# Attention and ternary FFN block: new order of the front end, bias spread by TensorE, row additions as accumulating transfers

**Profiler page.** The page is one execution under the profiler, slowest core; times in us unless marked ns, Lnnn a source line. Parts: engine busy times, 40 slices in busy tenths (PEclk is TensorE's granted clock), DMA queues, the critical chain, the costliest instruction groups (busy, mean ns, idle before and its releaser), DMA issues.

```text
span 93.8 us, 1115 instructions; the slowest of 8 cores (87.4 to 93.8 us)
## 1 busy us (share of the span) xinstructions
PE 81.9 (87%) x372; PEld 65.7 (70%) x372; DVE 67.8 (72%) x128; ACT 44.3 (47%) x76; POOL 42.7 (46%) x48
## 2 busy tenths in 40 slices
PE   5758999928999999999579999999999999999900
PEld 5625444315787778887468898889998889999800
DVE  0000299998999985869999999986568688975560
ACT  5000026992815474253408989436044989422220
POOL 1000004288319008869990551873943955044330
PEclk9999999986588888888888888888888888888888
DMA  1699999999720000000000000000000000006211
GB/s 48 97 246 163 259 335 350 242 234 279 189 52 0 0 7 0 3 0 0 0 0 0 0 0 3 7 0 0 0 3 0 0 0 0 0 7 247 86 59 56
DMA packets 5302, 6.97 MB, mean 74 GB/s; under 512 B 816, under 2 KB 4272, under 8 KB 5296
## 3 DMA queue, kind: packets, MB, share of 16 engines
q1 hardware_dynamic: 5296, 6.90, 27.6%
HBM read 5.85 MB, written 1.05 MB: 73 GB/s over the span
## 4 chain that ended last, share of the span: by engine, by line
PE 48%; DVE 16%; POOL 12%; issue 9%; DMA 8%; SPq 3%; POOLq 1%; DVEq 0%
PE ps L253 46%; DMA bqk_rows<-bqk 8%; POOL k_tok L787 5%; DVE w1q L651 4%; DVE xs L682 3%; DVE qk_max L580 3%; POOL xs L790 3%; SPq L208 3%; DVE qk_pre L575 3%; POOL qk_pre L774 2%; DVE qk_pre L584 1%; POOL rstd L813 1%; PE ps L333 1%; PE ps L302 1%; POOLq L41 1%
## 5 line engine op out<-in xcount | busy, mean ns | idle before, releaser
L253 PE MATMUL ps<-wqk,xt 128*128 128x512 f32 (+1 forms) x40 | 16.0, 541 | 1.9 <-DMA xt<-x_t 1.6
L253 PE MATMUL ps<-w2q,h_hi 128*128 128x256 f32 x64 | 17.3, 306 | 0.0
L253 PE MATMUL ps<-w2q,h_lo 128*128 128x256 f32 x64 | 17.2, 305 | 0.0
L774 POOL TENSOR_TENSOR qk_pre<-qk_pre,qk_max 128x512 f32<-128x512 f32 x5 | 5.3, 1058 | 21.4 <-DVE qk_max L580 21.4
L253 PEld LDWEIGHTS ps<-w2q,h_hi 128*128 128x128 f32 x64 | 14.1, 220 | 0.1
L253 PEld LDWEIGHTS ps<-w2q,h_lo 128*128 128x128 f32 x64 | 14.1, 220 | 0.1
L575 DVE TENSOR_TENSOR qk_pre<-ps,bqk_rows 128x512 f32<-128x512 f32 x8 | 5.5, 684 | 11.6 <-DMA bqk_rows<-bqk 11.2
L821 POOL TENSOR_TENSOR h_lo<-h_full,h_hi 128x512 fp32r<-128x512 f32 x7 | 10.2, 1454 | 8.1 <-ACT h_full L521 6.1
L253 PEld LDWEIGHTS ps<-wqk,xt 128*128 128x128 f32 x40 | 7.7, 202 | 8.7 <-issue 5.8
L253 PE MATMUL ps<-x_hi,w1q 128*128 128x512 f32 x32 | 11.5, 454 | 1.7 <-DVE thr L640 1.7
L520 ACT ACTIVATE h_hi<-ps,b_col 128x512 fp32r<-128x512 f32 x12 | 8.4, 703 | 9.3 <-PE ps L253 9.2
(11 more groups left out here) (65 smaller groups left out, 132.2 us busy)
## 6 DMA issues: line engine op xcount, KB each, us to landing
w<-w_t SPq DMA_DIRECT2D x4, 512.0 KB, 11.9
xs<-x SPq DMA_DIRECT2D x2, 512.0 KB, 12.1
xt<-x_t SPq DMA_DIRECT2D x1, 512.0 KB, 9.1
out<-res SPq DMA_DIRECT2D x1, 512.0 KB, 3.0
out<-res SPq DMA_DIRECT2D x4, 128.0 KB, 1.8
wqk<-wqk_t SPq DMA_DIRECT2D x2, 128.0 KB, 3.5
xt<-x_t SPq DMA_DIRECT2D x2, 128.0 KB, 3.7
wqk<-wqk_t SPq DMA_DIRECT2D x1, 256.0 KB, 4.9
```

The costliest lines, as they stand in the source:

```text
L253: return nc.tensor.matmul(dst, lhs, rhs, start=start, stop=stop)
L774: nc.gpsimd.tensor_tensor(heads(qk_pre[:, j, :]), heads(qk_pre[:, j, :]), qk_max[:, j, :].unsqueeze(2).to_broadcast([P, 2 * HEADS, HD]), A ...
```

**Timings so far.**

| what | value |
|---|---|
| median of 3 runs | 92.39 us (91.72 to 95.05) |
| span of the profiled execution | 93.8 us (slowest of 8 cores, 87.4 to 93.8) |
| time of the profiled execution itself | not given apart from its span |
| TensorE busy | 81.9 us, 87% |
| VectorE busy | 67.8 us, 72% |
| ScalarE busy | 44.3 us, 47% |
| GpSimd busy | 42.7 us, 46% |
| granted TensorE clock, median of die 0 / die 1 | 0.951 / 0.890 |

**Computes.**

```python
# x: (16, 512, 256), 16 heads of 16
q, k, v = x @ Wq.T + bq, x @ Wk.T + bk, x @ Wv.T + bv        # split in heads
qe = exp(q - max(q, head)); ke = exp(k - max(k, head))       # max over the head's 16
kv = einsum('bhsd,bhse->bhde', ke, v); k_sum = sum(ke, tokens)
y = einsum('bhqd,bhde->bhqe', qe, kv) / (qe . k_sum + 1e-6)
x = layernorm(x + y @ Wo.T + bo)
ternary(W) = clip(round(W / (mean(abs(W)) + 1e-5)), -1, 1)   # W1: (1024, 256), W2: (256, 1024)
h = relu(x @ ternary(W1).T + b1)
x = layernorm(x + h @ ternary(W2).T + b2)
```

**Modification.**

- Loads are laid out on the host as they lie in SBUF and come in fewer transfers. The first two hold the q/k weights and half of the first batch's x for one half c each (384 KB each). ScalarE's queue loads the small constants.
- The q/k bias comes as one row of 2 KB; TensorE spreads it over the partitions with a product with ones, and ScalarE copies it out. Before, a transfer of 256 KB did that.
- All subtractions of the maximum run on GpSimd (before: three of eight on VectorE).
- The second batch's attention products stand beside the first batch's, ahead of all of FFN1; TensorE's, VectorE's and ScalarE's orders are changed to match. VectorE now also makes the high part of odd chunks in batch 0.
- The additions of bo and b2 become transfers from SBUF to SBUF with an accumulating add, issued by GpSimd, into the tile of x itself.
- The threshold of a weight matrix is one operation on VectorE instead of two, as TensorE adds both halves' sums. The epsilon of the layernorms is put in with a third group in the statistics instead of by an operation of its own.

```diff
-WARM_UP = 6
+WARM_UP = 5
...
-        def shifted_by_pool(b, j):
-            return int(j % 2 == 1 or (b, j) == (1, 2))
         def high_by_dve(b, f):
-            return f % 2 if b == 1 else 0
+            return f % 2
         def low_by_pool(b, f):
-            return int(f % 2 == 1 and f < NF - 1 or (b, f) == (0, NF - 2))
+            return int(f % 2 == 1 and f < NF - 1)
         def up_to(choice, engine, b, last, per):
             return sum(choice(bb, i) == engine for bb in range(NB) for i in range(per) if (bb, i) <= (b, last))
+        def w_part(w, i, half):
+            if i == 0:
+                return w[:, :, half * F // 2:(half + 1) * F // 2]
+            return w[:, half * NF // 2:(half + 1) * NF // 2, :]
...
-            wqk_src = wqk_t.rearrange("(c p) n -> p c n", p=P)
-            xt_src = [x_t[b].rearrange("(c p) t -> p c t", p=P) for b in range(NB)]
-            w1_src = w1_t.rearrange("(c p) n -> p c n", p=P)
-            w2_src = w2_t.rearrange("(c p) n -> p c n", p=P)
             for c in range(ND):
-                load(wqk[:, c, 0:D], wqk_src[:, c, 0:D], s_w[f"wq{c}"])
-                load(xt[0][:, c, 0:S // 2], xt_src[0][:, c, 0:S // 2], s_xt[c])
-            load(wqk[:, :, D:2 * D], wqk_src[:, :, D:2 * D], s_w["wk"])
-            load(xt[0][:, :, S // 2:S], xt_src[0][:, :, S // 2:S], s_xt_rest)
-            load(bqk_rows[:, :], bqk.to_broadcast([P, 2 * D]), s_w["bqk"])
-            load(xt[1][:, :, :], xt_src[1], s_xt_second)
-            for c in range(2):
-                load(w1[:, c, :], w1_src[:, c, :], s_w[f"w1_{c}"])
+                load(lead_sb[:, c, :], lead[:, c, :], s_lead[c])
+            load(xt_rest[:, :, :], x_rest, s_xt_rest)
+            load(xt_second[:, :, :], x_second, s_xt_second)
...
+            load(w1[:, 0, :], w1_t[:, 0, :], s_w["w1_0"])
             load(xs[0][:, :, :], x[0].rearrange("(p j) c -> p j c", j=NJ), s_x[0])
-            load(wv[:, :, :], wv_t.rearrange("(c p) n -> p c n", p=P), s_w["wv"])
-            load(bv_col[:, :], bv, s_w["bv"])
-            load(mask[:, :], mask_c, s_w["mask"])
-            load(ident[:, :], ident_c, s_w["ident"])
+            load(w1[:, 1, :], w1_t[:, 1, :], s_w["w1_1"])
+            load(wvo[:, :, :, :], wvo_t, s_w["wvo"])
+            for half in range(2):
+                rows = slice(half * NF // 2, (half + 1) * NF // 2)
+                load(w2[:, rows, :], w2_t[:, rows, :], s_w[f"w2_{half}"])
             load(xs[1][:, :, :], x[1].rearrange("(p j) c -> p j c", j=NJ), s_x[1])
...
-            def qk_part(b, j, c, cols=slice(0, 2 * D)):
-                return mm(ps[:, QK[b][j], cols], xt[b][:, c, j * P:(j + 1) * P], wqk[:, c, cols], c == 0, c == ND - 1)
+            def x_cols(b, j, c):
+                if b == 1:
+                    return xt_second[:, c, j * P:(j + 1) * P]
+                if j < NJ // 2:
+                    return lead_sb[:, c, 2 * D + j * P:2 * D + (j + 1) * P]
+                return xt_rest[:, c, (j - NJ // 2) * P:(j - NJ // 2 + 1) * P]
+            def qk_part(b, j, c):
+                if b == 1 and j == NJ - 1 and c == 0:
+                    pe.wait_ge(bias_ready, 1)
+                part = mm(ps[:, QK[b][j], :], x_cols(b, j, c), lead_sb[:, c, 0:2 * D], c == 0, c == ND - 1)
+                if c == ND - 1:
+                    part.then_inc(qk_done, 1)
             def k_total(b):
                 pe.wait_ge(k_tok_ready, (NJ - 1) * (b + 1))
                 mm(ps[:, KV[b], 0:D], ones[:, :], k_tok[:, :], True, True).then_inc(ksum_done, 1)
-            def g_half(b, c, tiles=range(NJ)):
-                pe.wait_ge(exp_done, NJ * b + NJ)
+            def g_half(b, c):
...
             def q_transpose(b):
-                pe.wait_ge(s_w["ident"], 16)
-                if b == 0:
-                    pe.wait_ge(qk_added, NJ)
-                else:
-                    pe.wait_ge(x1lo_ready, ND * b)
+                pe.wait_ge(s_w["consts"], 16)
+                pe.wait_ge(thr_done, b + 1)
...
             def weight_total(i):
                 pe.wait_ge(w_abs, 2 * i + 2)
-                if i == 0:
-                    pe.wait_ge(qk_added, NJ + 3)
-                else:
-                    pe.wait_ge(qt_ready, ND)
-                mm(ps[:, GAMMA[i], 0:2], ones[:, :], wsum[:, i, :], True, True).then_inc(w_total, 1)
+                pe.wait_ge(qk_added, (NJ, NB * NJ)[i])
+                for c in range(2):
+                    last = mm(ps[:, GAMMA[i], 0:1], ones[:, :], wsum[:, i, c:c + 1], c == 0, c == 1)
+                last.then_inc(w_total, 1)
...
-                            if n == 0:
-                                pe.wait_ge(thr_done, 4)
-                                pe.wait_ge(r1_done, 2)
+                            if n < 2:
+                                pe.wait_ge(r1_done, n + 1)
                             if b == 0 and f % (NF // 2) == 0:
                                 pe.wait_ge(w_quant, 1 + f // (NF // 2))
                             if n >= NH:
                                 pe.wait_ge(h_ready, n - NH + 1)
-                            if F1[n % NH] in F2[0][:NJ - 1] and NF <= n < NF + NH:
-                                pe.wait_ge(r2_done, NJ - 1)
...
+            pe.wait_ge(const_set, 1)
             for _ in range(WARM_UP):
                 mm(ps[:, WARM, 0:P], ones[:, :], ones[:, :], True, True)
-            for half in (slice(0, D), slice(D, 2 * D)):
+            pe.wait_ge(s_w["bqk"], 16)
+            mm(ps[:, BIAS, :], ones[0:1, :], bqk_row[:, :], True, True).then_inc(bias_done, 1)
+            for c in range(ND):
+                pe.wait_ge(s_lead[c], 16)
+                for j in range(NJ // 2):
+                    qk_part(0, j, c)
+            pe.wait_ge(s_xt_rest, 16)
+            for j in range(NJ // 2, NJ):
                 for c in range(ND):
-                    if half.start == 0:
-                        pe.wait_ge(s_w[f"wq{c}"], 16)
-                        pe.wait_ge(s_xt[c], 16)
-                    else:
-                        pe.wait_ge(s_w["wk"], 16)
-                    last = qk_part(0, 0, c, half)
-            last.then_inc(qk_done, 1)
-            for j in range(1, NJ):
-                if j == NJ // 2:
-                    pe.wait_ge(s_xt_rest, 16)
-                for c in range(ND):
-                    last = qk_part(0, j, c)
-                last.then_inc(qk_done, 1)
-            def qk_second(j, c, cols=slice(0, 2 * D)):
-                if j == 0 and c == 0:
-                    pe.wait_ge(s_xt_second, 16)
-                part = qk_part(1, j, c, cols)
-                if c == ND - 1 and cols.stop == 2 * D:
-                    part.then_inc(qk_done, 1)
+                    qk_part(0, j, c)
+            pe.wait_ge(s_xt_second, 16)
             for j in range(NJ - 1):
                 for c in range(ND):
-                    qk_second(j, c)
-            g_half(0, 0, range(1))
+                    qk_part(1, j, c)
             k_total(0)
-            g_half(0, 0, range(1, NJ))
+            for c in range(ND):
+                qk_part(1, NJ - 1, c)
+            weight_total(0)
+            g_half(0, 0)
             g_half(0, 1)
-            for c in range(ND):
-                qk_second(NJ - 1, c, slice(0, D))
+            g_half(1, 0)
             kv_product(0)
+            k_total(1)
+            g_half(1, 1)
             q_transpose(0)
-            weight_total(0)
-            qk_second(NJ - 1, 0, slice(D, 2 * D))
             m_product(0)
-            qk_second(NJ - 1, 1, slice(D, 2 * D))
+            weight_total(1)
+            kv_product(1)
             o_product(0)
-            g_half(1, 0)
-            k_total(1)
-            weight_total(1)
-            g_half(1, 1)
+            q_transpose(1)
+            m_product(1)
+            o_product(1)
             x1_transpose(0)
-            kv_product(1)
             ffn1(0, (0, 1))
             for f in range(2, NF):
                 ffn1(0, (f,))
-                if f == 2:
-                    m_product(1)
-                if f == 4:
-                    q_transpose(1)
-                if f == 6:
-                    o_product(1)
             for chunks in (range(NF - 2), range(NF - 2, NF)):
...
-            ffn2(0, 2, range(2))
             x1_transpose(1)
-            ffn2(0, 2, range(2, NF))
+            ffn2(0, 2)
...
+            act.dma_start(bqk_row[:, :], bqk).then_inc(s_w["bqk"], 16)
+            act.dma_start(const_cols[:, :], consts).then_inc(s_w["consts"], 16)
+            act.dma_start(bo_b2_rows[:, :, :].rearrange("p a d -> p (a d)"), bo_b2.to_broadcast([P, 2 * D])).then_inc(s_w["bo_b2"], 16)
...
+            act.wait_ge(bias_done, 1)
+            nc.scalar.copy(bqk_rows[:, :], ps[:, BIAS, :]).then_inc(bias_ready, 1)
             exp_tile(0, 0)
-            signs(0, 0)
             exp_tile(0, 1)
             sums(0, 0)
             exp_tile(0, 2)
-            signs(0, 1)
+            exp_tile(0, 3)
             sums(0, 1)
-            exp_tile(0, 3)
```

(199 more changed lines are left out.)

168 lines of the change are left out of this document (58 added, 110 removed).

**Forecast.** TensorE was taken as the bound: 5.6 us start, 77 us products and 2.5 us waits put its last product at 85.1 against 86.96; with 0.17 us off the tail and 1 us for slow products, 89.3 us, range 86.5 to 92.0.

**After the run.** The edit cost 5.4% of the run time.

| | before | after |
|---|---|---|
| median of 4 runs | 92.31 us (91.72 to 95.05) | 97.62 us (96.74 to 99.38) |
| ratio of after to before | | 1.054, 95% interval 1.047 to 1.061 |
| profiled execution: own time, span of the slowest core | own time not given, 93.8 us | 96.74 us, 94.9 us |
| busy on the slowest core (5 before, 1 after): TensorE, VectorE, GpSimd | 81.9, 67.8, 42.7 us | 78.9, 62.6, 38.2 us |
| the same on core 1 of both, with its span | 75.0, 66.2, 45.4 of 87.4 us | 78.9, 62.6, 38.2 of 94.9 us |

The account below looks back on a forecast made before the run.

Parts of the forecast that it names:

- The gap term of the sum: New TensorE waits: 0.5 us first total of k, 0.7 first hidden product, 1 second quantised weights, 0.3 elsewhere; 2.5 in all.
- TensorE's start (5.6 us): At the front, the bigger first load makes products start near 5.6 us instead of 4.45 us.
- its products (77 us): On TensorE after the start, about 77 us of products that the change keeps.
- 1 us for the second half of the quantised W2: Ahead of FFN2's second half, TensorE was expected to wait 1 us for the second quantised weights.
- a possible gain of 1 us: Products that ran slowly at 21 to 26 us, where the clock line falls to 6 and 5 tenths: 1 us allowed.
- VectorE's earlier start: At the front, with a 2 KB bias row spread by TensorE, VectorE begins near 8 us instead of 11.2.
- priced at 0.5: At the first total of k, a new TensorE wait of 0.5 us was expected.
- Moving the row additions off GpSimd: Four row additions become accumulating transfers, so VectorE should carry the second batch's attention before FFN without holding TensorE up.
- the two rows that the prediction took for this: VectorE slow beside GpSimd: normalisations of one shape took 2.80 us against 0.73 without it; one quantisation took 3.37 us.
- a way to a slower kernel (94.5 us): Slow accumulating transfers, or VectorE holding back the weights' second half, end near 94.5 us; chance of slower 0.08.
- Its first half: In the slower case, the accumulating transfers that replace the row additions are slow to issue and to land.
- Its second half: In the slower case, VectorE, with both batches' normalisations before FFN and four quantisations, delays the weights' second half by 5 us.

**Why the prediction was wrong.**

The prediction was 89.3 us, with 86.5 to 92.0 as range, and faster as the likely outcome. The kernel took 97.62 us against 92.31 (1.054, interval 1.047 to 1.061).

**The main cause.** The second batch's attention products were pulled out of the first batch's FFN1 and put ahead of it. FFN1 then lasts 7.9 us on TensorE instead of 14.4, while VectorE still has second batch residuals and statistics, both quantisations of W2 and the low parts to do. TensorE ran dry: gaps of 2.96, 1.56 and 1.38 us, 5.9 us together, and from about the end of the second one on its clock was granted at half (1.2 instead of 2.4 GHz) for 6.8 us, which cost another 3.6 us in the same stage. That stage took 15.80 us instead of 6.32, and the 2.0 us won ahead of it did not pay for that. With the old order put back (its banks and its split of the high and low parts with it) and every other part of the change kept, the kernel took 90.67 us, against 93.04 for the kernel before on the same chip.

**The gap term of the sum failed.** The prediction added TensorE's start (5.6 us), its products (77 us) and its waits (2.5 us, of them 1 us for the second half of the quantised W2) to 85.1 us for its last product. That frame was right. On core 1 of after the last product ends at 90.3 us: 5.6 us of start, 74.4 us of products, of which 3.6 us are due to the half clock, and 10.3 us of gaps. So the waits were too small by 7.8 us. The wait for W2 alone was 2.96 us, the one for the low part of chunk 5 was 1.56 us, and one for a PSUM bank that the transposes use was 1.38 us; the last two weren't in the sum. The products were too large by 2.6 us, which hid part of the miss: they had been read on a core whose mean clock was 0.838, and on core 1 of the kernel before, at 0.968, they took 72.0 us. The work of VectorE between the first layernorm and the last low part could be read from the trace of the kernel before; it was to be set against 7.9 us of FFN1, not against the 14.4 us that stood there.

**No price was set on what a gap does to the clock.** The prediction counted a slow stretch of before as a possible gain of 1 us, and none as a loss. After, the clock was at half for 6.8 us on every core, right behind the first two gaps. With 14 useless products in the first gap that dip vanished on all cores and the time was 96.28 us, 1.035 of before instead of 1.054. This agrees with the Trainium skill, "TensorE: Matmul & The Clock Gate", section "HAM oscillation — how this bites in real kernels", which warns that idle gaps between matmuls throttle the engine. The price stood in the kernel before, on cores that the prediction did not read: on six of eight TensorE waited 3.3 us ahead of the first batch's transposes, with 3.4 or 6.8 us of half clock behind it. The change removed this gap and made a dearer one.

**VectorE's earlier start did not come.** The prediction let it begin near 8 us instead of 11.2. It began at 11.17 us on core 1 and at 9.9 to 11.2 us over all cores, against 9.7 to 13.3 us before. The first q/k products did start at 5.57 us (5.6 predicted), but by luck. The estimate was for the large first load, which was there by about 4.7 us; what TensorE was still busy with was the product that spreads the bias, 2.07 us from 3.57 us on. The two first transfers feed two tiles half by half, so the first tile is complete only after three q/k products. They followed each other without a gap until 11.1 us, each in two records of mostly 1.1 us. Also, the first half of W1 now landed at 16.96 us, and ScalarE waited for it ahead of the third exponential; the first total of k was at 22.32 us, where a gap of 1.80 us (0.4 to 2.8 us by core) had been priced at 0.5.

**What was right.** Moving the row additions off GpSimd does free VectorE. With them back on GpSimd as arithmetic the kernel took 100.48 us, 1.083 of before: over 2 us slower still. This agrees with the Trainium skill, "SBUF — State Buffer", section "SBUF: two separate sides", which describes a lock on the ports shared by VectorE and GpSimd; the run shows one quantisation of 3.37 us beside an addition and one of 1.27 us without. But one of the two rows that the prediction took for this was misread: on that core the normalisation of 2.80 us ran beside GpSimd's product of q with the sum of k (41.44 to 43.80 us), which the change keeps. The prediction also named a way to a slower kernel (94.5 us), and gave slower a chance of 0.08. Its first half, slow accumulating transfers, was false. Its second half, VectorE holding back the second half of the weights behind the normalisations, was the true one, though it is 2.96 us of 10.3 us of gaps.

**What the single moves did.** Sparing VectorE both quantisations of W2 (FFN2 then uses plain signs) brought back only 1.8 us, since the low parts come next. Moving one group of products (3.7 us) from ahead of FFN1 into it brought nothing: 98.61 us against 98.54 for the changed kernel on the same chip. The gap ahead of FFN2 closed, and one of 4.48 us opened ahead of FFN1, with the half clock behind it. So no single wait is the cause. The old order covers two long VectorE stretches (the first layernorm, then W2 and the low parts) with two different groups of the second batch's products; the new one has filler for only one. How much each engine's order contributes wasn't tried, nor how much the four high parts of about 0.4 us that VectorE took over in the first batch's FFN1, nor the new order with VectorE's work split anew.

**What to carry to other kernels.**

When a change moves products away from between others, don't ask whether the engine that computes them has the same total; ask what it will do during each long stretch of the engine that feeds it, stage by stage, with the new length of the stage. Price idle gaps of TensorE of this kind at more than their length: here 5.9 us of gaps came with 3.6 us lost at half clock. And judge the parts of a combined change one by one: here the loads, the bias, the subtractions and the transfers gave about 2% together, and the order took 7 to 8%. Read more than one core of the trace: the page's core of before hid a gap that six others had.

**What the runs showed of the hardware that was not expected.**

- More work made the kernel faster: 14 products that nothing reads, 3.3 us long, in a gap of TensorE took 1.8 us off, as the clock stayed at full speed behind it.
- A fall of the granted clock follows the gap wherever it is moved: behind the gap of 2.96 us at 57 us in the changed kernel, behind the one of 4.48 us at 41 us when one group of products was moved; there the granted clock was 0.66 as the mean of 10.1 us. The kernel before had one too, behind a gap of 3.3 us that ended between 43 and 46 us on six of its cores.
- An accumulating transfer of 512 KB from SBUF to SBUF occupied GpSimd for 1.2 to 1.5 us and landed 5.5 us after its issue, against 2.4 us of GpSimd for the same addition as arithmetic. It added nothing to the 1.8 us by which a run's time exceeds its longest span.
